# Second attention of a two-layer gated transformer block: two additions of odd tiles' sums and four additions of beta as accumulating transfers begun by GpSimd

## The chip, the cores and the metric

The kernel runs on one core of one Trainium2 chip. The metric is device microseconds of one execution; the times below are those of three runs of the kernel before. The profile is one further execution, taken by the hardware profiler.

## The reference, cut to what matters

The input x has 4 sequences of 512 tokens of 256 numbers, 2048 tokens in all. Four steps each add to x:

```python
x = x + tanh(g_xattn[0]) * L0_xattn(layernorm(x), ctx, ctx, ...)
x = x + tanh(g_ffn[0])   * L0_ffn(layernorm(x), ...)            # 8 experts, 2 for each token, and a shared one
x = x + tanh(g_xattn[1]) * L1_xattn(ctx, layernorm(x), ...)     # the second attention
x = x + tanh(g_ffn[1])   * L1_ffn(layernorm(x), ...)            # 8 experts, 2 for each token
```

The second attention is linear: k and v come from the 64 tokens of ctx, `kv = einsum('bthd,bthe->bhde', k, v)`, `att = einsum('bqhd,bhde->bqhe', q, kv) / sqrt(16)`, and it ends in a layer norm with parameters:

```python
return layer_norm(att + decoder_seq, ln_gamma, ln_beta)   # (y - mean) * rsqrt(var + 1e-5) * gamma + beta
```

## The kernel before, in words

Everything is written with explicit semaphores and no scheduler: each engine has its own program in order, and what stands first on an engine holds up all behind it. x lives on the chip as `x_sb`, a part of `x_arena`, 128 partitions by 16 tiles of 256 numbers. Work on it goes by batch b (one sequence, four tiles, `batch(b)`, 512 KB). A DMA of a batch moves 512 rows of 1 KB, four for each partition.

**Between the first expert stage and the second attention.** In the expert stage `ffn(0)` GpSimd adds each finished tile of 128 rows to a table in DRAM, by indirect accumulating DMAs (line L870): even tiles to `x_sum`, odd tiles to `odd_sum`. After its end, SyncE (SP) loads both tables back by batches: L787 brings `x_sum` into `x_sb`, L785 and L789 bring `odd_sum` into `odd_rows[b]` (parts of `work` for batches 0 and 1, of `raw` for 2 and 3). Behind them in SP's program stand three loads of 2 MB, `weights<-split_dram` (L791, 128 rows of 16 KB each), and then loads of ten units of weights for the second expert stage (L643, L644, rows of 2 KB and 1 KB); then the stores of the updated x (L683).

**The second attention** has these steps for each batch; the order in which VectorE (DVE) does them is written out by hand at the end of its program:

- `merge(b)` (L2238): x = x + odd_rows[b] for the whole batch, which then counts as ready (`ln_done`).
- `x_statistics(b)` (L2218, L2225, L2227, L2246): mean and variance of x for each token.
- TensorE transposes x (`turned1`, L1390), ScalarE copies it out (`read_out1`, L1707), TensorE multiplies by the folded keys and values (`attention1`, L1401) and adds the bias (`bias1`, L1406), ScalarE sums squares (`attended_squares`, L1693). TensorE's order is `attention1(b)`, `turned1(b+1)`, `bias1(b)`.
- `add_beta(b)` (L2251): x = x + beta, once TensorE has transposed the batch (`tp_done`); beta is the same row for all tokens.
- `scale_attended(b)` (L2258, L2259): attention times gamma, into `scaled`, and the variance for the norm.
- `add_attention1(b)` (L2269): x = x + scaled * rstd, which needs the beta of the batch (`beta_ready`) and marks x updated.
- `router_moments(b)` (L2218 again) and `shift1(b)` (L2233): the norm for the router of the second expert stage, and then ScalarE's `norm_router` (L1675).

GpSimd's only part is `mid_roots`, a power of 4 numbers per partition (L928 with exponent 0.5, L930 with -0.5), 12 times, in the order `MID_NORMS = [0, 1, 2, 4, 3, 5, 8, 6, 9, 7, 10, 11]`. Numbers 0 to 3 are the norms of x for batches 0 to 3, numbers 4 to 7 those of the attention, numbers 8 to 11 those for the router. The last is followed by the routing, and then by the second expert stage, `ffn(1)`.

Of the kernel before, what the change touches and what calls it, by code (L numbers as in the profile page):

```python
# [26 lines left out]
ALU = mybir.AluOpType  # L27
AX = mybir.AxisListType.X

P = 128  # L30
B, S, D = 4, 512, 256
# [4 lines left out]
TB = S // P  # L36
# [5 lines left out]
ROUTED = (2 * T + E * (P - 1)) // P  # L42
# [41 lines left out]
def build(nc, a, const, out):  # L84
    with ExitStack() as ctx:
# [12 lines left out]
        odd_sum = dram("odd_sum", [T + P, D], F32)  # L98
# [70 lines left out]
        work = sb("work", [P, 4096], F32)  # L169
# [66 lines left out]
        router_xln = [area.rearrange("p (t d) -> p t d", t=TB) for area in  # L236
                      (last_place[:, 0:1024], last_place[:, 1024:2048], *(weights[:, 0, :].bitcast(F32)[:, at:at + 1024] for at in (2048, 3072)))]
        router_xlnT = last_place[:, 2048:4096].rearrange("p (k c s) -> p k c s", k=2, c=DC)
        odd_rows = [area.rearrange("p (t d) -> p t d", t=TB) for area in (work[:, 2048:3072], work[:, 3072:4096], raw[:, 0, :], raw[:, 1, :])]
        scaled = raw[:, :, :].rearrange("p k (t d) -> p k t d", t=TB)  # L240

        diag = work[:, 0:1024].rearrange("p (k t r) -> p k t r", k=2, t=TB)
# [262 lines left out]
        def half_no(b, h):  # L505
            return 2 * b + h + 1
# [9 lines left out]
        def norm1(kind, b):  # L516

            return B * kind + b
# [85 lines left out]
        def batch_of(rows, b):  # L604
            return rows[b * S:(b + 1) * S, :].rearrange("(t p) d -> p t d", p=P)
# [3 lines left out]
        def _(sp):  # L609
# [173 lines left out]
            for b in range(B):  # L783
                if b == 0:
                    sp.dma_start(odd_rows[b], batch_of(odd_sum, b)).then_inc(in_x[b], 16)  # L785
                    sp.wait_ge(added[0], 16 * (ROUTED + 1) // 2)
                sp.dma_start(x_sb[:, TB * b:TB * b + TB, :], batch_of(x_sum[0], b)).then_inc(in_x[b], 16)  # L787
                if b:
                    sp.dma_start(odd_rows[b], batch_of(odd_sum, b)).then_inc(in_x[b], 16)  # L789
            for p in range(1, 4):  # L790
                sp.dma_start(weights[:, SHARED - p, :], split_dram[:, SLOT * (p - 1):SLOT * p]).then_inc(slots_in, 16)  # L791
# [21 lines left out]
        def _(pool):  # L813
# [110 lines left out]
            def mid_roots(i, after):  # L924

                pool.wait_ge(var1_ready, after)
                if i < B:
                    nc.gpsimd.tensor_tensor(mid_shift[:, i, :], mid_rstd[:, i, :], plus_half, ALU.pow).then_inc(rstd1_ready, 1)  # L928
                else:
                    nc.gpsimd.tensor_tensor(mid_rstd[:, i, :], mid_rstd[:, i, :], minus_half[:, :], ALU.pow).then_inc(rstd1_ready, 1)  # L930

            nc.gpsimd.memset(plus_half, 0.5).then_inc(consts_ready, 1)
            pool.wait_ge(consts_ready, 6)
            for count, i in enumerate(MID_NORMS):
                mid_roots(i, count + 1)
                if i == norm1(2, B - 2):
                    pool.wait_ge(shift_ready, B - 1)
                    router_rows_low(0)
# [5 lines left out]
        def _(pe):  # L944
# [437 lines left out]
            folded(2)  # L1382

            def turned1(b, h):
                pe.wait_ge(ln_done, 2 * B + 2 * b + 2)
                if b:
                    pe.wait_ge(xlnT_ready, half_no(b - 1, h))
                for c in range(DC):
                    for t in range(2):
                        m = nc.tensor.transpose(half_ps(h)[:, c, t * P:t * P + P], x_sb[:, TB * b + 2 * h + t, c * P:c * P + P], ident)  # L1390
                m.then_inc(tp_done, 1)
# [379 lines left out]
        def _(dve):  # L1771
# [106 lines left out]
            def batch(b):  # L1878
                return x_sb[:, TB * b:TB * b + TB, :]
# [355 lines left out]
            def merge(b):  # L2235

                dve.wait_ge(in_x[b], 48)
                V.tensor_tensor(batch(b), batch(b), odd_rows[b], ALU.add).then_inc(ln_done, 2)  # L2238

            def x_statistics(b):  # L2240

                dve.wait_ge(ln_done, 2 * B + 2 * b + 2)
                statistics1(lambda t: x_sb[:, TB * b + t, :], 0)
                variance1(0, b)
                dve.wait_ge(var1_ready, MID_NORMS.index(norm1(0, b)) + 1)
                V.tensor_scalar(mid_shift[:, norm1(1, b), :], mid_rstd[:, norm1(0, b), :], EPS, None, ALU.mult)  # L2246

            def add_beta(b):

                dve.wait_ge(tp_done, B + half_no(b, 1))  # L2250
                V.tensor_tensor(batch(b), batch(b), beta.unsqueeze(1).broadcast_to([P, TB, D]), ALU.add).then_inc(beta_ready, 1)  # L2251

            def scale_attended(b):

# [6 lines left out]
            def add_attention1(b):  # L2261

                i = norm1(1, b)
                dve.wait_ge(attended, TB * (b + 1))
                dve.wait_ge(rstd1_ready, rstd1_count(1, b))
                dve.wait_ge(beta_ready, b + 1)
                for t in range(TB):
                    x_tile = x_sb[:, TB * b + t, :]
                    V.scalar_tensor_tensor(x_tile, scaled[:, b % 2, t, :], mid_rstd[:, i, t:t + 1], x_tile, ALU.mult, ALU.add).then_inc(x_updated, 1)  # L2269
# [22 lines left out]
            x_statistics(0)  # L2292
            merge(1)
            x_statistics(1)
            merge(2)
            add_beta(0)
            x_statistics(2)
            merge(3)
            scale_attended(0)
            x_statistics(3)  # L2300
            add_attention1(0)
            add_beta(1)
            scale_attended(1)
            router_moments(0)
            add_attention1(1)
            add_beta(2)
            shift1(0)
            scale_attended(2)
            router_moments(1)
            add_attention1(2)  # L2310
            add_beta(3)
            shift1(1)
            scale_attended(3)
            router_moments(2)
# [32 lines left out]
```

## Time and profile before

| | before |
|---|---|
| median of three runs | 704.62 us |
| the three runs | 701.89, 704.62, 709.42 us |
| the profiled execution's own time | 705.09 us |
| its span, first to last instruction | 702.1 us |
| mean granted TensorE clock | 0.982 |
| DVE busy | 450.4 us, 64% of the span |
| GpSimd (POOL) busy | 300.2 us, 43% |
| the second attention, merge(0) to the last router moments | 411.4 to 449.1 us |

The profiled execution's time is 3.0 us more than its span: what lies outside the first and last instruction. Times of the trace count from the start of the span. "POOL" is GpSimd, "SPq" the instructions by which SyncE begins transfers, "ISA" and "BN_STATS" names of the instruction lists.

### The profile page before, as it was taken

To read this page: it belongs to the slowest core of one execution; us is meant where nothing else is said; L and a number is where in the kernel's file an instruction comes from. 1 tells how busy PE (TensorE), PEld (TensorE's weight loads), DVE (VectorE), ACT (ScalarE), POOL (GpSimd) and SP (SyncE) were. 2 spreads that over 40 slices of the span, in tenths; PEclk is the share of its full clock that TensorE was granted. 3 is DMA by queue.
4 is the path that set the end of the run, shared out by engine and by line. 5 is a ranking of instruction groups with operands and counts; after the bars stand their busy time and mean duration, and the time that the engine had idled before them with its cause. 6 is when DMAs were issued, how large, how long until landed. Compare 5 with 4: busy or idle time off the path is not lost.

```text
span 702.1 us, 21726 instructions
## 1 busy us (share of the span) xinstructions
PE 672.2 (96%) x7504; PEld 573.2 (82%) x7505; DVE 450.4 (64%) x1150; ACT 453.4 (65%) x1150; POOL 300.2 (43%) x221
## 2 busy tenths in 40 slices
PE   6999999999899999999999999999999999999992
PEld 4533766788799899989999988767999999999992
DVE  4866664758688766676654579865986545544541
ACT  3565776555399787777756558734987666666560
POOL 1102443445527655555554323302455555555431
PEclk9999999999999999999999999879999999999997
DMA  8973021236189766989866399953644444544431
GB/s 275 377 269 100 1 31 59 64 99 234 56 265 261 131 141 140 235 211 238 220 152 112 49 295 410 373 183 94 146 77 74 76 77 76 87 68 77 78 48 22
DMA packets 110678, 104.96 MB, mean 149 GB/s; under 512 B 53067, under 2 KB 96085, under 8 KB 109734
## 3 DMA queue, kind: packets, MB, share of 16 engines
q1 hardware_dynamic: 95126, 83.27, 39.0%
q0 software_dynamic: 14976, 20.58, 19.0%
q8 instruction: 23, 0.38, 0.2%
q10 hardware_dynamic: 528, 0.52, 0.2%
q14 instruction: 25, 0.20, 0.1%
HBM read 64.84 MB, written 28.23 MB: 133 GB/s over the span
## 4 chain that ended last, share of the span: by engine, by line
PE 72%; DVE 10%; DMA 7%; ACT 4%; issue 3%; POOL 2%; SPq 1%; POOLq 0%; DVEq 0%; ACTq 0%
PE bank L1278 9%; PE bank L1280 9%; PE bank L1279 9%; PE bank L1291 9%; PE bank L1293 8%; PE bank L1292 8%; PE bank L965 3%; DMA x_arena<-token_rows,gather_now 2%; PE bank L1017 2%; DMA out<-x_arena,add_now 2%; PE bank L1019 1%; PE bank L1018 1%; DMA x_arena<-x_arena 1%; PE bank L1166 1%; PE bank L1168 1%
## 5 line engine op out<-in xcount | busy, mean ns | idle before, releaser
L1627 ACT ACTIVATE work<-bank,b_cols 128x128 f32<-128x128 f32 x624 | 178.7, 387 | 129.3 <-PE bank L1280 126.8
L1278 PE MATMUL bank<-x_arena,weights 128*128 128x128 f16 x1248 | 213.1, 219 | 1.9 <-issue 1.0
L1280 PE MATMUL bank<-x_arena,weights 128*128 128x128 f16 x1248 | 213.1, 219 | 0.0
L1279 PE MATMUL bank<-x_arena,weights 128*128 128x128 f16 x1248 | 213.1, 219 | 0.0
L2120 DVE TENSOR_TENSOR work<-work 128x512 f16<-128x512 f32 x156 | 101.1, 690 | 111.8 <-ACT work L1635 111.7
L1291 PE MATMUL bank<-weights,work 128*128 x624 | 170.2, 273 | 1.5 <-issue 1.4
L1293 PE MATMUL bank<-weights,work 128*128 x624 | 170.1, 273 | 0.0
L1292 PE MATMUL bank<-weights,work 128*128 x624 | 170.1, 273 | 0.0
L848 POOL DMA_INDIRECT x_arena<-token_rows,gather_now x78 | 84.3, 1080 | 137.7 <-DVE gather_now L2114 90.9
L1278 PEld LDWEIGHTS bank<-x_arena,weights 128*128 x1248 | 122.1, 98 | 3.8 <-issue 2.4
L1279 PEld LDWEIGHTS bank<-x_arena,weights 128*128 x1248 | 122.1, 98 | 0.8
L1280 PEld LDWEIGHTS bank<-x_arena,weights 128*128 x1248 | 122.1, 98 | 0.0
L870 POOL DMA_INDIRECT out<-x_arena,add_now x39 | 63.5, 1628 | 82.8 <-DMA out<-x_arena,add_now 36.4
L1635 ACT ACTIVATE work<-work 128x512 f16<-128x512 f32 x156 | 92.2, 663 | 0.0
L842 POOL TENSOR_TENSOR weights<-weights 128x512 f16<-128x512 f32 x31 | 45.6, 1475 | 61.2 <-ACT weights L1528 61.1
L1291 PEld LDWEIGHTS bank<-weights,work 128*128 128x128 f16 x624 | 61.0, 98 | 10.0 <-issue 3.2
L1293 PEld LDWEIGHTS bank<-weights,work 128*128 128x128 f16 x624 | 61.1, 98 | 7.0
L1292 PEld LDWEIGHTS bank<-weights,work 128*128 128x128 f16 x624 | 61.1, 98 | 6.1
L1855 DVE SCALAR_TENSOR_TENSOR weights<-weights 128x1024 f16<-128x1024 f32 x42 | 53.1, 1284 | 8.2 <-ACT weights L1508 8.0
L1522 ACT ACTIVATE weights<-bank,b_cols 128x256 f32<-128x256 f32 x64 | 26.8, 471 | 31.7 <-PE bank L1168 29.7
L1508 ACT ACTIVATE weights<-weights 128x1024 f16<-128x1024 f32 x42 | 45.0, 1130 | 0.0
L870 POOL DMA_INDIRECT x_sum<-x_arena,add_now x20 | 39.3, 1965 | 11.4 <-issue 7.8
(247 smaller groups left out, 1171.1 us busy)
## 6 DMA issues: line engine op xcount, KB each, us to landing
weights<-in_L_ffn_W SPq DMA_DIRECT2D x76, 256.0 KB, 7.0
raw<-in_L_ffn_W SPq DMA_DIRECT2D x44, 256.0 KB, 4.4
split_dram<-row_arena SPq DMA_DIRECT2D x12, 512.0 KB, 5.9
weights<-split_dram SPq DMA_DIRECT2D x3, 2048.0 KB, 16.8
odd_sum<-padding_row SPq DMA_DIRECT2D x1, 2176.0 KB, 13.0
token_rows<-row_arena SPq DMA_DIRECT2D x1, 2072.0 KB, 7.0
weights<-in_L_ffn_sW SPq DMA_DIRECT2D x8, 256.0 KB, 7.2
x_sum<-x_arena SPq DMA_DIRECT2D x4, 512.0 KB, 3.8
```

The source lines that it names most:

```text
L848: nc.gpsimd.indirect_dma_start(out=rows_in_words[:, k, :], out_offset=None, in_=token_rows[n], in_offset=bass.IndirectOffsetOnAxis(ap=gath ...
L870: nc.gpsimd.indirect_dma_start(out=sums, out_offset=bass.IndirectOffsetOnAxis(ap=add_now[:, k:k + 1], axis=0), in_=y_sb[:, k, :], in_offse ...
L1278: nc.tensor.matmul(o, w1_at[f][c][0].block(), hi, start=c == 0, stop=False)
L1279: nc.tensor.matmul(o, w1_at[f][c][0].block(), lo, start=False, stop=False)
L1280: m = nc.tensor.matmul(o, w1_at[f][c][1].block(), hi, start=False, stop=c == DC - 1)
L1291: nc.tensor.matmul(y_ps[k], lo, w2_at[f].block(), start=f == 0, stop=False)
L1292: nc.tensor.matmul(y_ps[k], hi, w2_at[f].block(), start=False, stop=False)
L1293: m = nc.tensor.matmul(y_ps[k], hi, w2_low_at[f % 2].block(), start=False, stop=f == FC - 1)
L1627: m = nc.scalar.activation(hid[:, k, f * P:f * P + P], h_ps[k][half][:, g * P:g * P + P], ACT.Gelu, bias=b1_cols[n][:, f, bass.ds(e, 1)], ...
L1635: nc.scalar.activation(hid_hi[:, k, f], hid[:, k, f], ACT.Copy).then_inc(hi_done[n], 1)
L1855: V.scalar_tensor_tensor(split_to(n, u, 1), raw_at(n, u), W_SCALE, split_to(n, u, 0), ALU.mult, ALU.subtract).then_inc(split_lo, 1)
L2120: V.tensor_tensor(hid_lo[:, k, f], hid[:, k, f], hid_hi[:, k, f], ALU.subtract).then_inc(hid_ready[half][n], 1)
```

## The change

For batches 2 and 3, SP no longer loads `odd_sum` into `raw`, and `merge(2)` and `merge(3)` are gone from DVE. GpSimd begins a transfer in their place (`add_odd`) that reads `odd_sum` from DRAM and adds it to x in `x_sb`. For all four batches, `add_beta` leaves DVE, and GpSimd begins a transfer that adds beta, broadcast over the batch's four tiles, to x in `x_sb`. Batches 0 and 1 keep `merge` on DVE. `x_statistics(2)`, `x_statistics(3)`, `turned1(2, h)` and `turned1(3, h)` wait until the transfer for their batch has landed (`added_odd`), `add_attention1(b)` until beta's has (`beta_ready`). GpSimd itself waits: `add_odd(3)` until `add_odd(2)` has landed, `add_beta(b)` until `add_beta(b-1)` has.

```diff
@@ SP
-                if b:
+                if b == 1:
                     sp.dma_start(odd_rows[b], batch_of(odd_sum, b)).then_inc(in_x[b], 16)
@@ GpSimd
+            def add_odd(b):
+                pool.wait_ge(added_odd, 16 * (ROUTED // 2 + b - 2))
+                pool.wait_ge(in_x[b], 32)
+                nc.gpsimd.dma_start(x_sb[:, TB * b:TB * b + TB, :], batch_of(odd_sum, b), accum_op=ALU.add).then_inc(added_odd, 16)
+
+            def add_beta(b):
+                pool.wait_ge(var1_ready, MID_NORMS.index(norm1(0, b)) + 1)
+                pool.wait_ge(tp_done, B + half_no(b, 1))
+                if b:
+                    pool.wait_ge(beta_ready, 16 * b)
+                nc.gpsimd.dma_start(x_sb[:, TB * b:TB * b + TB, :], beta.unsqueeze(1).broadcast_to([P, TB, D]), accum_op=ALU.add).then_inc(beta_ready, 16)
+
             for count, i in enumerate(MID_NORMS):
                 mid_roots(i, count + 1)
+                if i == norm1(0, 0):
+                    add_odd(2)
+                if i == norm1(0, 1):
+                    add_odd(3)
+                    add_beta(0)
+                if i == norm1(1, 0):
+                    add_beta(1)
+                if i == norm1(0, 3):
+                    add_beta(2)
+                if i == norm1(1, 1):
+                    add_beta(3)
@@ TensorE, turned1(b, h); the same in x_statistics(b) on DVE
-                pe.wait_ge(ln_done, 2 * B + 2 * b + 2)
+                if b < 2:
+                    pe.wait_ge(ln_done, 2 * B + 2 * b + 2)
+                else:
+                    pe.wait_ge(added_odd, 16 * (ROUTED // 2 + b - 1))
@@ DVE, add_attention1(b)
-                dve.wait_ge(beta_ready, b + 1)
+                dve.wait_ge(beta_ready, 16 * (b + 1))
@@ DVE, the order written out by hand
             merge(1)
             x_statistics(1)
-            merge(2)
-            add_beta(0)
             x_statistics(2)
-            merge(3)
             scale_attended(0)
             x_statistics(3)
             add_attention1(0)
-            add_beta(1)
             scale_attended(1)
             router_moments(0)
             add_attention1(1)
-            add_beta(2)
             shift1(0)
             scale_attended(2)
             router_moments(1)
             add_attention1(2)
-            add_beta(3)
```

On GpSimd, from its first power of the second attention (L928) to its last four, the list of instructions changes as follows. L938 is `add_odd`, L946 `add_beta`, `picks` the place where beta lies.

```order
 L932 MEMSET places 128x4
-L928 TENSOR_TENSOR lg<-lg,places 128x4 x3
+L928 TENSOR_TENSOR lg<-lg,places 128x4
+L938 DMA x_arena<-odd_sum 128x4x256
+L928 TENSOR_TENSOR lg<-lg,places 128x4
+L938 DMA x_arena<-odd_sum 128x4x256
+L946 DMA x_arena<-picks 128x4x256
+L928 TENSOR_TENSOR lg<-lg,places 128x4
 L930 TENSOR_TENSOR lg<-lg,minus_half 128x4
+L946 DMA x_arena<-picks 128x4x256
```

Six transfers now stand between the powers; behind these rows come two more of L946 with one power ahead of each, and only then the powers for the router, numbers 8, 6, 9, 7, 10 and 11 of `MID_NORMS`.

On DVE, from the end of `x_statistics(1)` on, before (L2238 is `merge(2)`, L2251 `add_beta(0)`, the four rows from L2218 are `x_statistics(2)`, the next L2238 is `merge(3)`, L2258 is in `scale_attended(0)`):

```order
L2246 TENSOR_SCALAR lg<-lg 128x4
L2238 TENSOR_TENSOR x_arena<-x_arena,raw 128x1024
L2251 TENSOR_TENSOR x_arena<-x_arena,picks 128x1024
L2218 BN_STATS ln_stats<-x_arena 128x6 x4
L2225 BN_AGGR r_a<-ln_stats 128x2 x4
L2227 TENSOR_SCALAR lg<-r_a 128x4
L2246 TENSOR_SCALAR lg<-lg 128x4
L2238 TENSOR_TENSOR x_arena<-x_arena,raw 128x1024
L2258 TENSOR_TENSOR raw<-bank,padding_row 128x512 x2
```

and in the changed kernel, where the same steps have the lines L2277, L2246, L2253, L2255, L2277 and L2284:

```order
L2277 TENSOR_SCALAR lg<-lg 128x4
L2246 BN_STATS ln_stats<-x_arena 128x6 x4
L2253 BN_AGGR r_a<-ln_stats 128x2 x4
L2255 TENSOR_SCALAR lg<-r_a 128x4
L2277 TENSOR_SCALAR lg<-lg 128x4
L2284 TENSOR_TENSOR raw<-bank,padding_row 128x512 x2
```

`x_statistics(2)` now stands directly behind `x_statistics(1)`, and no other work of DVE lies between.

## Rows read from the trace of the kernel before

**Rows 1.** The page: the span, DVE, and 40 slices with clock and DMA share.

```profile
span 702.1 us, 21726 instructions
PE 672.2 (96%) x7504; PEld 573.2 (82%) x7505; DVE 450.4 (64%) x1150; ACT 453.4 (65%) x1150; POOL 300.2 (43%) x221
PEclk9999999999999999999999999879999999999997
DMA  8973021236189766989866399953644444544431
```

**Rows 2.** The chain that ended last, 413 to 450 us: start, us, what.

```profile
423.81 0.53 issue
424.34 0.67 DVE raw L2258
...
434.71 0.54 DVE x_arena L2251
...
440.74 1.22 DVE x_arena L2251
...
446.96 2.08 ACT weights L1675 x4
```

**Rows 3.** The timeline of DVE: start, us, line, operation, idle before.

```profile
418.15 1.25 DVE L2238 TENSOR_TENSOR x_arena<-x_arena,raw 128x1024 f32<-128x1024 f32 x1
419.32 1.21 DVE L2251 TENSOR_TENSOR x_arena<-x_arena,picks 128x1024 f32<-128x1024 f32 x1
420.45 1.40 DVE L2218 BATCH_NORM_STATS2 ln_stats<-x_arena 128x6 f32<-128x256 f32 x4
...
435.84 0.16 DVE L2233 SCALAR_TENSOR_TENSOR lg<-r_a,lg 128x4 f32<-128x4 f32 x1
...
440.74 1.22 DVE L2251 TENSOR_TENSOR x_arena<-x_arena,picks 128x1024 f32<-128x1024 f32 x1
441.88 0.16 DVE L2233 SCALAR_TENSOR_TENSOR lg<-r_a,lg 128x4 f32<-128x4 f32 x1
...
445.18 1.67 DVE L2269 SCALAR_TENSOR_TENSOR x_arena<-raw,lg,x_arena 128x256 f32<-128x256 f32 x4
```

**Rows 4.** The timeline of GpSimd: the first power, and the first for the router.

```profile
414.79 2.10 POOL L928 TENSOR_TENSOR lg<-lg,places 128x4 f32<-128x4 f32 x1 [9.69 <-DVE lg L2227]
...
433.26 1.21 POOL L930 TENSOR_TENSOR lg<-lg,minus_half 128x4 f32<-128x4 f32 x1 [0.93 <-DVE lg L2227]
```

**Rows 5.** SP's line L787, loads of x_sum by batch: from issue to landing.

```profile
L787 SPq DMA_DIRECT2D x_arena<-x_sum x4: 377/508/1306, 407.3 to 410.1; - x4
DMA to landing us min/median/max: 4.0/6.0/8.7
```

**Rows 6.** SP's line L791, the three loads of 2 MB: from issue to landing.

```profile
L791 SPq DMA_DIRECT2D weights<-split_dram x3: 432/434/1417, 413.1 to 415.0; - x3
DMA to landing us min/median/max: 13.4/16.8/21.4
```

**Rows 7.** GpSimd's line L870 from 520 to 700 us, 128 rows of 1 KB each.

```profile
L870 POOL DMA_INDIRECT out<-x_arena,add_now x35: 1549/1577/2026, 520.1 to 693.2; - x35
DMA to landing us min/median/max: 3.7/4.1/4.5
```

**Rows 8.** DMA queues, 694 to 696 us, a piece of one such L870: packets, MB, share.

```profile
q0 software_dynamic: 85, 0.09, 37.8%
```

**Rows 9.** DMA queues, 415.5 to 417 us: the plain loads of rows of 1 KB.

```profile
q1 hardware_dynamic: 525, 0.52, 109.8%
```

**Rows 10.** DMA queues, 432 to 434 us: rows of 16 KB.

```profile
DMA packets 49, 0.79 MB, mean 397 GB/s; under 512 B 0, under 2 KB 0, under 8 KB 0
q1 hardware_dynamic: 48, 0.79, 94.2%
```

**Rows 11.** DMA queues, 433 to 442 us: loads of units of weights.

```profile
q1 hardware_dynamic: 2205, 3.28, 102.8%
```

**Rows 12.** Windows: us, busy time of each engine, PEclk, DMA share, GB/s.

```profile
440.00:447.00 7.00, 6.84 (x52) 5.32 (x51) 6.93 (x23) 6.61 (x15) 2.73 (x3) 1.00 1.07 366
447.00:455.00 8.00, 6.73 (x38) 4.99 (x38) 5.97 (x17) 5.05 (x9) 3.07 (x2) 0.79 1.08 376
455.00:466.00 11.00, 11.00 (x53) 8.84 (x52) 6.22 (x33) 5.24 (x9) 0.00 (x0) 0.53 0.24 88
```

More of the change, by code:

```diff
@@ L238, in build @@
         router_xlnT = last_place[:, 2048:4096].rearrange("p (k c s) -> p k c s", k=2, c=DC)
-        odd_rows = [area.rearrange("p (t d) -> p t d", t=TB) for area in (work[:, 2048:3072], work[:, 3072:4096], raw[:, 0, :], raw[:, 1, :])]
+        odd_rows = [area.rearrange("p (t d) -> p t d", t=TB) for area in (work[:, 2048:3072], work[:, 3072:4096])]
         scaled = raw[:, :, :].rearrange("p k (t d) -> p k t d", t=TB)
@@ L2240, in x_statistics @@
             def x_statistics(b):
-                dve.wait_ge(ln_done, 2 * B + 2 * b + 2)
+                if b < 2:
+                    dve.wait_ge(ln_done, 2 * B + 2 * b + 2)
+                else:
+                    dve.wait_ge(added_odd, 16 * (ROUTED // 2 + b - 1))
                 statistics1(lambda t: x_sb[:, TB * b + t, :], 0)
@@ L2246, in x_statistics @@
                 V.tensor_scalar(mid_shift[:, norm1(1, b), :], mid_rstd[:, norm1(0, b), :], EPS, None, ALU.mult)
-            def add_beta(b):
-                dve.wait_ge(tp_done, B + half_no(b, 1))
-                V.tensor_tensor(batch(b), batch(b), beta.unsqueeze(1).broadcast_to([P, TB, D]), ALU.add).then_inc(beta_ready, 1)
             def scale_attended(b):
```

## The prediction, made before the changed kernel had run

> **What bounds the kernel now.** I read the page first: TensorE is busy for most of the span, so a change to DVE can only matter where DVE is waited for [rows 1]. The chain of waits gives that place. From 424.34 to 446.8 us it runs on DVE almost alone, and among its pieces stand additions of beta, L2251; only then does ScalarE take over (L1675) [rows 2]. So DVE bounds this stretch, and each instruction removed from it is worth its own step. The timeline of DVE gives that step: `add_beta(3)` starts at 440.74 and its successor at 441.88, 1.14 us; the merge of batch 2 costs 1.17 us in the same way [rows 3]. Before 424 the chain runs on TensorE and ScalarE; there DVE has a few us to spare. The other resource is the DMA engines: their share stays at 9 tenths or more from about 407 to 450 us [rows 1], and the windows from 440 to 455 show 1.07 and 1.08 of 16 engines' time [rows 12]. They are full just where the change asks them for more.
>
> **What the change removes.** Six DVE instructions, 6 x 1.15 = 6.9 us of work. Three of them, the additions of beta for batches 1 to 3, lie in the stretch that DVE bounds: 3 x 1.14 = 3.4 us. The two merges and beta of batch 0 end before 424.34 and are off the chain. So the gain is 3.4 us at most. SP also loses two loads of 512 rows. A plain row takes 109.8% x 1.5 x 16 / 525 = 0.050 us of an engine's time [rows 9], so the queue of SP is 2 x 512 x 0.050 / 16 = 3.2 us shorter, and what stands behind starts earlier by that.
>
> **What it adds: a chain of landings.** The program of GpSimd makes four transfers wait for each other, whatever DVE does. `add_odd(2)` is issued after the first power, which ends at 414.79 + 2.10 = 416.9 [rows 4]; its x has landed by then (the loads of x_sum take 6.0 us from an issue at about 409) [rows 5]. `add_odd(3)` waits for its landing, `add_beta(0)` goes out right behind, `add_beta(1)` waits for that to land, `add_beta(2)` for the next, `add_beta(3)` for the one after. The power number 8, which `shift1(0)` on DVE needs, stands behind `add_beta(3)` on GpSimd. So `shift1(0)` can't begin before 416.9 + four landings + the issue of `add_beta(3)` + one power. An issue I take at 1.6 us, the time of the nearest row, L870 [rows 7] (it has a fourth of the rows; SP spends 0.4 to 1.3 on the same shape [rows 5], four times L870 would be 6.3), and a power at 1.2 [rows 4]: 2.8 us.
>
> From `shift1(0)` to `add_attention1(3)` DVE took 445.18 - 435.84 = 9.34 us, 8.2 without one addition [rows 3]. The changed kernel is not slower as long as `shift1(0)` begins by 445.18 - 8.2 = 437.0, that is as long as the four landings sum to 437.0 - 2.8 - 416.9 = 17.3 us.
>
> **The price of a landing.** No row shows an accumulating transfer of 512 rows. L870 with 128 rows takes 4.1 us from issue to landing [rows 7], and a row of it 37.8% x 2 x 16 / 85 = 0.142 us of an engine [rows 8]; 8 rows for each engine are 1.1 us, so 3.0 us are fixed. Below, a row into the chip's own memory could cost no more than a plain one, 0.050. I take 0.10, half way, for the direction differs from that of either. With 32 rows for each engine: 3.0 + 3.2 = 6.2 us alone (4.6 and 7.5 at the ends). A landing as good as free is excluded: the shortest load of the same size took 4.0 [rows 5].
>
> They are not alone. A row of 16 KB holds an engine for 94.2% x 2 x 16 / 48 = 0.63 us [rows 10], one of the unit loads 102.8% x 9 x 16 / 2205 = 0.067 on average [rows 11]. The 2 MB loads are 384 / 16 = 24 such rows for each engine, 15.1 us. The last of them landed at 415.0 + 21.4 = 436.4 [rows 6], so their data moved from about 419.5 to 435; with 3.2 us less ahead it will be 416.3 to 431.4. `add_odd(2)` comes into the middle of that. I assume that an engine takes one row of each queue in turn.
>
> The Trainium skill, "DMA: Bandwidth & Descriptors", section "Queues, rings and completion order", says that each engine goes round its queue rows at packet granularity, a packet being several descriptors. With four 1 KB rows for a turn `add_odd(2)` would come out near 428 and not 436.5; no row of this case shows the two sizes together, and my sum doesn't use it.
>
> **The sum.** `add_odd(2)`: first rows at 416.9 + 1.6 = 418.5; 20 rows of 16 KB are left for each engine, 20 x (0.63 + 0.10) = 14.6, to 433.1; its other 12 rows alternate with unit loads, 12 x 0.17 = 2.0; completion 3.0 - 1.6 = 1.4: landed at 436.5. `x_statistics(2)`, which began at 420.45 [rows 3], waits for this with all of DVE behind it, and `turned1(2)` with `bias1(1)` behind it. `add_odd(3)`: 3.0 + 32 x 0.17 = 8.4, to 444.9. `add_beta(0)`: 64 rows from the same start, 3.0 + 64 x 0.17 = 13.9, to 450.4. `add_beta(1)`: the unit loads (5 MB, about 14 us of the engines, stretched by ours) are nearly over, 7.2, to 457.6. `add_beta(2)`: 6.2, to 463.8. Then 2.8: `shift1(0)` at 466.6, `add_attention1(3)` at 474.8 and not 445.18, 29.6 us later. What DVE needs for batch 0 and 1 in between (statistics 2.3, scale 1.3, addition 1.6, moments 2.2 us or so) fits between those landings. Behind `add_attention1(3)` the kernel is unchanged and waits for it by the same chain [rows 2]. The profiled execution took 705.1 us, 0.5 more than the median of the runs shown: 705.1 + 29.6 = 734.7, **735 us**.
>
> TensorE will stand idle where it was busy. Its clock was at 1.00 to 447, then 0.79 and 0.53 in the next windows [rows 12], part of the time at 1.2 of 2.4 GHz, after lighter work. More idle time ahead may lengthen or shift this; 11 us at half speed are worth up to 5 us, which I keep for the range.
>
> **Rivals.**
>
> 1. *The transfers run as if alone.* q0 gets its turns at once. With 0.10 for a row: landings 6.2, 9.4 (64 rows), 6.2, 6.2, sum 28.0; `add_attention1(3)` at 416.9 + 28.0 + 2.8 + 8.2 = 455.9, +10.7, 716 us. With 0.142: 7.5, 12.1, 7.5, 7.5, +17.3, 722 us. Against it: the full DMA engines [rows 12].
> 2. *The landings are short, and DVE's gain stays.* The mechanism is the chain of four landings on GpSimd; it decides at a sum of 17.3 us. With a row at 0.050 and no company the sum is 4.6 + 6.2 + 4.6 + 4.6 = 20.0, +2.7, 708 us; below 17.3 the time falls, and with 13.9 or less all 3.4 us are had, 701.7 us. Against it: the fastest plain load of this size, 4.0 us, and L870 with a fourth of it, at least 3.7 [rows 5, 7].
>    The Trainium skill, same page, section on the anatomy of a DMA begun by GpSimd, gives 2.0 us and the bytes at 436 GB/s for one such transfer. By that a landing would be 3.2 us, an estimate by that page, and this rival would hold; the traces have it longer.
> 3. *Starved.* The engines serve SP's queue first. Then nothing of `add_odd(2)` moves until the 16 KB rows and the unit loads are through, 416.3 + 15.1 + 14.3 = 445.7, instead of 418.5; on top of 17.3: +44, 749 us.
> 4. *The change doesn't do what it says:* the transfers land while DVE waits for something else anyway. That asks for `add_odd(2)` by about 422, within 5 us; it is a part of rival 2.
>
> **Chances.** The forecast (one row in turn, +20 to +40) 0.60; rival 1 (+8 to +20) 0.20; rival 2 with 4 (-3.5 to +8) 0.14; rival 3 (+40 and more) 0.06. From rival 2 0.02 fall to faster by over 1% (7 us, more than its mechanism gives, so only by a mistake of mine) and 0.11 to within 1%; the rest is slower, 0.87. One per cent is about what a measurement of this kernel tells from no change. The range leaves out most of rival 2 and the end of rival 3: 712 to 748.
>
> **What the profile after would show.** DVE's idle time before `x_statistics(2)` (L2246), put down to the transfer into x_arena: some 18 us if the sum is right, under 6 in rival 1. GpSimd's waits before each L946. `shift1(0)` (L2261) directly behind power number 8, with DVE idle before it. The landings of L938: first near 20 us, second near 8; of L946 near 14, 7, 6. The 16 KB rows beginning some 3 us earlier. The prediction is wrong if q0's rows cost far less beside q1's than one turn each, if the instruction on GpSimd takes many us for 512 rows, or if a stage ahead of `ffn(1)` had slack that I don't see.

## The result, and the profile after

The changed kernel takes 735.42 us (median; 731.26 to 742.04), the kernel before beside it 703.25 us (701.41 to 709.42). The ratio is 1.045, with a 95% interval of 1.0345 to 1.0555. The profiled execution took 733.74 us with a span of 731.9 us, against 705.1 and 702.1 before. The forecast was 735 us. Medians here and below are of all timed executions; two of e2's four and one each of e4's and e9's lie over 1.5% above the fastest of the same kernel.

The page of the changed kernel, its totals, beside [rows 1]:

```profile
PE 675.2 (92%) x7504; PEld 575.3 (79%) x7505; DVE 444.1 (61%) x1144; ACT 451.4 (62%) x1150; POOL 305.6 (42%) x227
```

DVE has 6 instructions fewer and is busy for 6.3 us less, nearly the 6.9 us that were counted. TensorE is busy for 3 us more. Neither says where 30 us went. The timeline of GpSimd does (start, us, line, operation, and in brackets the idle time before it with what ended that):

```profile
413.95 2.10 POOL L928 TENSOR_TENSOR lg<-lg,places 128x4 f32<-128x4 f32 x1 [10.02 <-DVE lg L2255]
416.36 1.42 POOL L938 DMA_DIRECT2D x_arena<-odd_sum  x1 [0.31 <-issue]
...
436.41 1.34 POOL L938 DMA_DIRECT2D x_arena<-odd_sum  x1 [17.56 <-DMA x_arena<-odd_sum]
437.24 1.82 POOL L946 DMA_DIRECT2D x_arena<-picks  x1
...
452.11 1.31 POOL L946 DMA_DIRECT2D x_arena<-picks  x1 [11.01 <-DMA x_arena<-picks]
...
459.11 1.32 POOL L946 DMA_DIRECT2D x_arena<-picks  x1 [4.63 <-DMA x_arena<-picks]
...
465.18 1.31 POOL L946 DMA_DIRECT2D x_arena<-picks  x1 [3.69 <-DMA x_arena<-picks]
466.00 1.55 POOL L930 TENSOR_TENSOR lg<-lg,minus_half 128x4 f32<-128x4 f32 x1
```

The six transfers are L938 (`add_odd`) and L946 (`add_beta`). Four of the six wait for the landing of the one ahead. The last row is power number 8. DVE is behind them (same columns):

```profile
436.14 1.41 DVE L2246 BATCH_NORM_STATS2 ln_stats<-x_arena 128x6 f32<-128x256 f32 x4 [18.70 <-DMA x_arena<-odd_sum]
...
446.75 1.41 DVE L2246 BATCH_NORM_STATS2 ln_stats<-x_arena 128x6 f32<-128x256 f32 x4 [7.11 <-DMA x_arena<-odd_sum]
...
451.66 1.67 DVE L2295 SCALAR_TENSOR_TENSOR x_arena<-raw,lg,x_arena 128x256 f32<-128x256 f32 x4 [2.68 <-DMA x_arena<-picks]
...
461.57 1.67 DVE L2295 SCALAR_TENSOR_TENSOR x_arena<-raw,lg,x_arena 128x256 f32<-128x256 f32 x4 [5.04 <-POOL lg L930]
...
467.58 0.16 DVE L2261 SCALAR_TENSOR_TENSOR lg<-r_a,lg 128x4 f32<-128x4 f32 x1 [4.34 <-POOL lg L930]
```

These are `x_statistics(2)` and `(3)`, `add_attention1(0)` and `(1)`, and `shift1(0)`. Their five waits sum to 37.9 us; before, DVE went through the same place almost without a wait [rows 3]. The fourth and fifth name a power on GpSimd, but the power itself stood behind an `add_beta` that had waited for a landing. The chain of waits over 414 to 470 us shows this without the detour. Its longest pieces:

```profile
418.86 17.54 issue
...
437.24 14.29 DMA x_arena<-picks
...
452.11 6.44 DMA x_arena<-picks
...
459.11 5.51 DMA x_arena<-picks
```

The first piece is called "issue" because the chain found no releaser for it; the row of the engine (17.56 us until DMA x_arena<-odd_sum) names it. This took the place of [rows 2], where the chain ran on DVE.

The queues (q0 carries GpSimd's transfers, q1 those of SP), 442 to 450 us, with `add_beta(0)` and `add_odd(3)` in flight, and 462 to 464.5 us, with `add_beta(2)` in flight and almost nothing beside it (packets, MB, share of 16 engines):

```profile
q0 software_dynamic: 888, 0.89, 68.9%
q1 hardware_dynamic: 893, 1.14, 48.2%
```

```profile
q0 software_dynamic: 366, 0.36, 100.8%
q1 hardware_dynamic: 83, 0.08, 9.4%
```

One row of q0 goes for one of q1, and alone a row of q0 takes 100.8% x 2.5 x 16 / 366 = 0.110 us of an engine, where 0.10 was assumed. That is 32 x 0.110 = 3.5 us for each engine, and `add_beta(2)` landed 5.5 us after its issue, so 2.0 us are the rest, where 3.0 were taken. Beside the rows of 16 KB, 420 to 430 us, the count and the two queues:

```profile
DMA packets 486, 4.01 MB, mean 401 GB/s; under 512 B 32, under 2 KB 255, under 8 KB 255
q1 hardware_dynamic: 263, 3.78, 90.4%
q0 software_dynamic: 223, 0.23, 14.1%
```

Of 486 packets 255 are under 2 KB: q0's 223 and 32 small ones. The other 231 are rows of 16 KB, so again one row of q0 goes for one of them, and q0 gets 14% of the engines.

### The profile page after: what moved, and what is told of

Read it like the earlier page. It is cut to its first block, busy times and chain, and to the rows that moved or that the text cites. A ratio compares the mean times of both kernels' runs of the same rounds, so it can differ in the third digit from the quotient of the medians.

```text
span 731.9 us, 21728 instructions
## 1 busy us (share of the span) xinstructions
PE 675.2 (92%) x7504; PEld 575.3 (79%) x7505; DVE 444.1 (61%) x1144; ACT 451.4 (62%) x1150; POOL 305.6 (42%) x227
## 4 chain that ended last, share of the span: by engine, by line
PE 68%; DMA 11%; DVE 7%; issue 7%; ACT 3%; POOL 3%; SPq 1%; DVEq 0%; ACTq 0%; POOLq 0%
PE bank L1305 9%; PE bank L1303 8%; PE bank L1304 8%; PE bank L1316 8%; PE bank L1317 8%; PE bank L1318 8%; DMA x_arena<-picks 4%; DMA x_arena<-token_rows,gather_now 2%; PE bank L990 2%; PE bank L1042 2%; DMA x_arena<-x_arena 2%; PE bank L1044 1%; PE bank L1043 1%; PE bank L1191 1%; PE bank L1193 1%
## 5 line engine op out<-in xcount | busy, mean ns | idle before, releaser
L1655 ACT ACTIVATE work<-bank,b_cols 128x128 f32<-128x128 f32 x624 | 176.5, 381 | 134.2 <-PE bank L1305 124.7
L870 POOL DMA_INDIRECT out<-x_arena,add_now x39 | 63.6, 1632 | 80.7 <-DVE x_arena L2165 35.0
L870 POOL DMA_INDIRECT x_sum<-x_arena,add_now x20 | 37.1, 1855 | 11.8 <-issue 8.2
## 6 DMA issues: line engine op xcount, KB each, us to landing
weights<-split_dram SPq DMA_DIRECT2D x3, 2048.0 KB, 17.8
odd_sum<-padding_row SPq DMA_DIRECT2D x1, 2176.0 KB, 13.9
```

The costliest lines, as they stand in the source:

```text
L870: nc.gpsimd.indirect_dma_start(out=sums, out_offset=bass.IndirectOffsetOnAxis(ap=add_now[:, k:k + 1], axis=0), in_=y_sb[:, k, :], in_offse ...
L1655: m = nc.scalar.activation(hid[:, k, f * P:f * P + P], h_ps[k][half][:, g * P:g * P + P], ACT.Gelu, bias=b1_cols[n][:, f, bass.ds(e, 1)], ...
```

## The experiments

Every kernel below was compared with the kernel before on the same chip. Its median there was 701.77, 701.41 and 701.37 us in the three groups e1 to e4, e5 to e8 and e9 to e11; the ratio of the row "after" is against the 703.25 us above. The kernels reach this stage at different times, 408.5 to 415.2 us in their profiled executions, so "between" counts from `merge(0)`, the first merge on DVE, to `add_attention1(3)`, both read from DVE's timeline. "To gelu" goes on from there to the first gelu of the expert stage behind (the row `work<-bank,b_cols` of ScalarE), and "clock" is the granted clock over that second stretch in the windows view. For e1 none is given, since that stretch holds a wait of another kind there. Below, "the stage" is the first stretch.

| kernel | median us | ratio (95%) | merge(0) | add_attention1(3) | between | to gelu | clock |
|---|---|---|---|---|---|---|---|
| before | | | 411.36 | 445.18 | 33.8 | 38.1 | 0.78 |
| after | 735.42 | 1.045 (1.0345 to 1.0555) | 410.52 | 475.80 | 65.3 | 35.4 | 0.92 |
| e1 loads later | 728.81 | 1.036 (1.028 to 1.0441) | 415.20 | 458.82 | 43.6 | 49.8 | |
| e2 rows of 2 KB | 736.41 | 1.051 (1.0432 to 1.0587) | 410.44 | 474.15 | 63.7 | 32.3 | 0.95 |
| e3 merges alone | 723.98 | 1.0327 (1.0262 to 1.0391) | 408.49 | 464.87 | 56.4 | 32.4 | 1.00 |
| e4 beta alone | 730.74 | 1.0374 (1.027 to 1.0478) | 410.55 | 470.30 | 59.8 | 38.1 | 0.78 |
| e5 own semaphores | 719.46 | 1.0239 (1.0192 to 1.0285) | 411.31 | 462.33 | 51.0 | 38.1 | 0.78 |
| e6 e5 and e2 | 709.99 | 1.0119 (1.0084 to 1.0155) | 410.66 | 454.25 | 43.6 | 32.7 | 1.00 |
| e7 GpSimd adds | 702.72 | 1.0006 (0.9982 to 1.0031) | 413.90 | 448.25 | 34.4 | 35.3 | 0.85 |
| e8 no beta | 700.82 | 0.9981 (0.9952 to 1.001) | 411.90 | 443.31 | 31.4 | 40.2 | 0.79 |
| e9 after again | 739.60 | 1.0521 (1.0451 to 1.0591) | 412.82 | 478.04 | 65.2 | 37.8 | 0.80 |
| e10 rows of 8 KB | 735.40 | 1.0465 (1.04 to 1.053) | 411.65 | 477.70 | 66.1 | 37.7 | 0.80 |
| e11 power first | 730.65 | 1.0402 (1.0339 to 1.0466) | 411.65 | 473.57 | 61.9 | 35.6 | 0.86 |

**e1, the loads later.** The three loads of 2 MB, and all of SP's queue behind them, wait for the last `add_beta`.

```diff
+            sp.wait_ge(beta_ready, 64)
             for p in range(1, 4):
                 sp.dma_start(weights[:, SHARED - p, :], split_dram[:, ...
```

> The changed kernel, with SP holding back its loads of 2 MB and of units until the last transfer of beta has landed, so that the six accumulating transfers meet no rows of SP's queue. Theory A (an accumulating row waits one row of SP's queue for each of its own, and the four landings in a chain set the time): landings of about 6.5, 6.5 with beta 0 some 3 us behind, 6.5, 6.5, so add_attention1(3) starts near 457 us against 475.8 in the changed kernel and 445.2 before: 12 us slower than before, if the later loads aren't waited for. Theory B (an accumulating transfer of 512 rows is slow by itself the first time, whatever runs beside it): the first landing stays near 20 us and the kernel 30 us slower than before. Theory C (the loads come too late then and the second expert stage waits for weights): landings as in A, but 20 us or more slower than before, with the wait in the second expert stage.

GpSimd's timeline:

```profile
421.04 1.42 POOL L939 DMA_DIRECT2D x_arena<-odd_sum  x1 [0.31 <-issue]
...
427.13 1.34 POOL L939 DMA_DIRECT2D x_arena<-odd_sum  x1 [3.59 <-DMA x_arena<-odd_sum]
...
436.16 1.31 POOL L947 DMA_DIRECT2D x_arena<-picks  x1 [4.34 <-PE bank L1419]
...
442.19 1.32 POOL L947 DMA_DIRECT2D x_arena<-picks  x1 [3.65 <-DMA x_arena<-picks]
...
448.19 1.31 POOL L947 DMA_DIRECT2D x_arena<-picks  x1 [3.62 <-DMA x_arena<-picks]
```

`add_odd(2)` landed 5.8 us after its issue instead of 19.8. The last two steps, from issue to issue, are 6.0 us each. So the company of SP's transfers made the long landings, as in theory A. The stage shrank by 21.7 us, and only 6 to 7 us of this reached the median, for SP's queue was now late. GpSimd's first gather of the next stage (L849) waited 37.2 us for token rows (`token_rows<-row_arena`) to land. The store of these rows stands behind 24 unit loads and the stores of x in SP's queue and went out at 488.82. This is theory C. The first gelu came at 508.59, 2.6 us before that of the changed kernel (511.22) instead of 17.0 (the 21.7, less 4.7 by which the stage began later here). Half of this run answers the question that was asked, and the other half is a wait that the experiment itself made.

**e2, rows of 2 KB.** The same 6 MB in 24 loads whose rows are an eighth as long; TensorE's wait for them counts 24 landings instead of 3.

```diff
-                sp.dma_start(weights[:, SHARED - p, :], split_dram[:, SLOT * (p - 1):SLOT * p]).then_inc(slots_in, 16)
+                for k in range(8):
+                    sp.dma_start(weights[:, SHARED - p, 1024 * k:1024 * (k + 1)], ...
```

> The changed kernel, with each of the three loads of 2 MB cut into eight loads of 256 KB, so that SP's rows are 2 KB and not 16 KB; bytes and their place in SP's queue stay. Theory A (turns by rows): the first landing falls from 20 to about 9 us, the second stays near 9, beta 0 lands near 14, then 9 and 9 since the engines stay full for longer; add_attention1(3) near 468 us, 23 us slower than before, 7 us faster than the changed kernel. Theory D (the engines share by bytes or time, not by rows): first landing stays near 20 us, the kernel 30 us slower than before.

GpSimd's timeline, and the queues from 419 to 426 us:

```profile
416.29 1.42 POOL L939 DMA_DIRECT2D x_arena<-odd_sum  x1 [0.32 <-issue]
...
427.84 1.34 POOL L939 DMA_DIRECT2D x_arena<-odd_sum  x1 [9.06 <-DMA x_arena<-odd_sum]
```

```profile
q1 hardware_dynamic: 929, 1.69, 70.1%
q0 software_dynamic: 467, 0.48, 42.1%
```

The landing fell from 19.8 to 11.3 us, though no byte less was moved: the length of the other queue's rows sets it. It fell by less than forecast, since more than one row of 2 KB goes for one of q0 here: 102 of q1's 929 rows are under 512 B, and the other 827 stand to 467 as 1.8 to 1. The Trainium skill ("DMA: Bandwidth & Descriptors", "SWDGE vs HWDGE vs iDMA") prefers packets of at most 4096 B, which would fit two rows of 2 KB; the rows of the result section don't fit it, where one row of 1 KB or so goes for one (893 to 888), and the 1.2 rows of 8 KB in e10 don't either. What decides this is open. The gain didn't last: SP's bytes were only moved later, `add_beta(0)` landed 14.9 us after its issue and `add_beta(1)` 10.7. The stage is 1.6 us shorter in all.

The median is no better than that of the change, yet the profiled execution (727.66) was 6 us faster. The mean granted clock of each timed execution tells these apart. For e2 the four are 727.66 us at 0.977, 733.84 at 0.964, 738.98 at 0.959 and 740.38 at 0.955. For the changed kernel they are 731.26 at 0.972, 733.74 at 0.970, 737.10 at 0.963 and 742.04 at 0.953, and e9, the same kernel, has 736.85 and 737.10 at 0.963. At like clocks e2 is 2 to 3 us faster, about what its stage shows; the rest of the 6 us goes with the clock.

**e3 and e4, one part alone.** e3 has the merges as transfers and beta on DVE; e4 the other way round, on the kernel before. e3's edit in short:

```diff
                     add_odd(3)
-                    add_beta(0)
-                if i == norm1(1, 0):
-                    add_beta(1)
...
             x_statistics(1)
+            add_beta(0)
             x_statistics(2)
```

> Only the part with the odd tiles' sums: batches 2 and 3 by accumulating transfers, beta added by DVE as before. Theory A (the landings of a chain): x_statistics(3) can begin only with the second landing, near 446 us, and from there DVE needs 18 us to add_attention1(3) as before: near 467 us, 22 us slower than before. Theory E (each part costs its share and the two add up to 30 us, four landings split two and two): about 15 us slower.

> Only the part with beta: four accumulating transfers, each begun after the one before has landed; the merges of batches 2 and 3 stay on DVE and SP's four loads as before. Theory A: beta 0 is issued near 419 us and now it is the one that meets the rows of 16 KB, landing about 22 us later near 441; then 8 and 8 us; the power for shift1(0) near 459, add_attention1(3) near 468: 22 us slower than before. Theory E (each part costs its share of 30 us): about 15 us slower. If a transfer within the chip's own memory isn't held up by rows of SP's queue, about 5 us slower.

DVE in e3, then in e4:

```profile
434.12 1.41 DVE L2239 BATCH_NORM_STATS2 ln_stats<-x_arena 128x6 f32<-128x256 f32 x4 [17.55 <-DMA x_arena<-odd_sum]
...
444.67 1.41 DVE L2239 BATCH_NORM_STATS2 ln_stats<-x_arena 128x6 f32<-128x256 f32 x4 [7.05 <-DMA x_arena<-odd_sum]
```

```profile
439.16 1.67 DVE L2280 SCALAR_TENSOR_TENSOR x_arena<-raw,lg,x_arena 128x256 f32<-128x256 f32 x4 [13.54 <-DMA x_arena<-picks]
```

The stage is 22.6 us longer in e3 and 26.0 in e4, and 31.5 with both, nearer to the 22 of theory A than to the 15 of theory E. In e4 `add_beta(0)` was issued at 418.72 and landed by 439.16, after 20.4 us, although beta and x are both on the chip: what is held up is not the reading from DRAM. The prices don't add up, since whichever transfer goes first meets the rows of 16 KB, and the other then comes later into an emptier queue.

**e5, own semaphores.** In the change, `add_odd(3)` waits for the landing of `add_odd(2)` and each `add_beta` for the one ahead because they count on one semaphore. Here each has its own or an idle one, and only `add_beta(3)`, which shares with `add_beta(0)`, still has a landing to wait for; that one had come before.

```diff
             def add_odd(b):
-                pool.wait_ge(added_odd, 16 * (ROUTED // 2 + b - 2))
                 pool.wait_ge(in_x[b], 32)
-                nc.gpsimd.dma_start(..., accum_op=ALU.add).then_inc(added_odd, 16)
+                nc.gpsimd.dma_start(..., accum_op=ALU.add).then_inc(odd_sem[b][0], 16)
...
-                if b:
-                    pool.wait_ge(beta_ready, 16 * b)
+                if b == 3:
+                    pool.wait_ge(beta_ready, 16)
```

> The changed kernel, with no landing on GpSimd's path: each transfer has a semaphore of its own, and GpSimd begins it in the same place without waiting for the one before to land. Theory A (the chain of landings costs, the engines' rows less): the first landing stays near 436 us, the others follow from one queue without a pause, odd 3 near 442, beta 0 near 447, and add_attention1(3) starts near 463 and not 475.8: 17 us slower than before. Theory F (the DMA engines' work alone sets it, and waiting for a landing costs nothing): as the changed kernel, 30 us slower than before.

GpSimd, then DVE:

```profile
416.85 1.42 POOL L940 DMA_DIRECT2D x_arena<-odd_sum  x1
...
419.08 1.59 POOL L940 DMA_DIRECT2D x_arena<-odd_sum  x1
419.90 2.07 POOL L948 DMA_DIRECT2D x_arena<-picks  x1
```

```profile
436.83 1.41 DVE L2248 BATCH_NORM_STATS2 ln_stats<-x_arena 128x6 f32<-128x256 f32 x4 [18.57 <-DMA x_arena<-odd_sum]
...
441.45 1.41 DVE L2248 BATCH_NORM_STATS2 ln_stats<-x_arena 128x6 f32<-128x256 f32 x4 [1.12 <-DMA x_arena<-odd_sum]
```

The first landing is as long as ever (20 us), the others hide behind it. The stage is 14.3 us shorter than in the change, so this is what the chain of waits on GpSimd costs; 17.2 us over the kernel before stay, nearly all of it the first landing.

**e6, both.** e5 with e2's loads.

> Both: own semaphores, and the loads of 2 MB cut into rows of 2 KB. Theory A (turns by rows, and a chain of landings): odd 2 lands near 425 us, odd 3 near 431, beta 0 near 437, the rest before DVE needs it by a few us at most; add_attention1(3) near 454: 9 us slower than before. If either part of the theory is wrong, it is no faster than the better of the two single edits.

The stage is 43.6 us, 21.7 shorter than in the change, and the ratio 1.0119. With landings unchained, shorter rows of the other queue pay. It is the best of the versions that keep all six transfers, and still slower than the kernel before: DVE waits 10 us for the first transfer and 6 for the others.

**e7, GpSimd adds by itself.** The kernel before, where GpSimd computes the additions of beta for batches 0 to 2; the fourth stays on DVE.

```diff
+            def add_beta(b):
+                pool.wait_ge(tp_done, B + half_no(b, 1))
+                pool.wait_ge(var1_ready, MID_NORMS.index(norm1(0, b)) + 1)
+                nc.gpsimd.tensor_tensor(x_sb[...], x_sb[...], beta..., ALU.add).then_inc(beta_ready, 1)
```

> The kernel before, with beta of batches 0, 1 and 2 added by GpSimd itself (an instruction of 128 x 1024, no transfer), and beta of batch 3 by DVE. GpSimd waits for nothing but its own order. If DVE bounds the stretch from 424 to 447 us, two additions of 1.14 us leave it: 2.3 us faster than before. Rival: an addition of 3 us or so on GpSimd delays the powers behind it, and DVE's additions and GpSimd's run slower beside each other: no gain, or up to 3 us slower.

GpSimd, then DVE at the same time:

```profile
421.65 4.84 POOL L938 TENSOR_TENSOR x_arena<-x_arena,picks 128x1024 f32<-128x1024 f32 x2
```

```profile
424.24 2.29 DVE L2257 TENSOR_SCALAR lg<-lg 128x4 f32<-128x4 f32 x1
426.44 1.21 DVE L2249 TENSOR_TENSOR x_arena<-x_arena,raw 128x1024 f32<-128x1024 f32 x1
...
430.68 1.68 DVE L2238 TENSOR_SCALAR lg<-r_a 128x4 f32<-128x4 f32 x1
```

No gain. An addition takes GpSimd 2.4 us, twice DVE's time, and while one runs a DVE instruction on 4 columns lasts 2.29 us instead of 0.17; it ends as GpSimd's pair of additions ends, at 426.5. A second one (L2238) lasts 1.68 us instead of 0.17 beside the third addition. The two hold-ups cost DVE 3.6 us, as much as three additions of 1.14 us had taken (3.4). Not every instruction is held: BATCH_NORM_STATS2, which began at 421.98 beside the first addition, took its usual 1.41 us. The Trainium skill ("SBUF — State Buffer", "SBUF: two separate sides") has a port that DVE and GpSimd share as an exclusive lock; the trace agrees, with 2.29 us beside 0.17.

**e8, no beta at all.** The kernel before, with the four additions of beta left out of the computation. It gives the most that taking them off DVE could give.

> The kernel before without any addition of beta in the second attention: this part of the computation is left out. It measures the most that the change could have gained on the side of beta. Expected 3.4 us faster than before (three additions of 1.14 us in the stretch that DVE bounds); rival: less than 1 us, if ScalarE or TensorE stands right behind DVE there.

`add_attention1(3)` comes 2.4 us earlier, counted from `merge(0)`, and the ratio is 0.9981, not to be told from 1. ScalarE shows how little of it goes on, in e8 and then in the kernel before:

```profile
446.92 2.06 ACT L1675 ACTIVATE weights<-x_arena,lg 128x256 f32<-128x256 f32 x4
```

```profile
446.96 2.08 ACT L1675 ACTIVATE weights<-x_arena,lg 128x256 f32<-128x256 f32 x4 [0.18 <-DVE lg L2233]
```

Before, L1675 waited 0.18 us for DVE. Without beta it waits for nothing. Counted from `merge(0)` it begins 0.6 us earlier (35.0 instead of 35.6), and the first gelu 0.4 us earlier. The chain of waits of e8 names what took over as the bound (start, us, what):

```profile
444.81 0.64 PE bank L1422 x4
445.48 0.60 ACT weights L1713
...
447.02 1.97 ACT weights L1675 x4
```

Ahead of these rows, from 420 to 439 us, it runs on TensorE without a gap (`turned1`, `bias1` and `attention1`, L1390, L1406 and L1401), where [rows 2] had DVE. So TensorE and ScalarE both stand just behind DVE.

**e9, the change once more,** unaltered, for the spread.

> The changed kernel once more, unaltered, on the same chip and in the same rounds as the next two: 30 us slower than before, 735 us or so. It is there because the first timing of the kernel with rows of 2 KB (736 us) didn't show the 6 us that its profiled execution did, and the changed kernel had been timed in other rounds.

The ratio is 1.0521 where the first timing of the same kernel gave 1.045, and the median 38 us above the kernel before where 30 were expected. The stage takes 65.2 us, as in the first profile (65.3). The span was 735.3 us, 3.4 more: the stage began 2.3 us later, the stretch behind it took 2.4 more, and later stages gave 1.3 back. That part goes with the clock (0.80 instead of 0.92 over the stretch).

**e10, rows of 8 KB.** As e2, with halves: six loads.

```diff
+                for k in range(2):
+                    sp.dma_start(weights[:, SHARED - p, 4096 * k:4096 * (k + 1)], ...
```

> The changed kernel, with each load of 2 MB cut in two, so that SP's rows are 8 KB. First landing by rows taken in turn: an 8 KB row holds an engine for half of 0.63, 0.31 us, so 3.0 + 32 x (0.31 + 0.10) = 16 us, between the 20 us with 16 KB and the 11 us with 2 KB. If the engines share by time, or if the loads' own order mattered and not the row, it stays near 20 or falls to 11. Time of the kernel: some 2 us below that of the changed kernel, at the edge of what can be told.

```profile
417.48 1.42 POOL L939 DMA_DIRECT2D x_arena<-odd_sum  x1 [0.30 <-issue]
...
435.55 1.34 POOL L939 DMA_DIRECT2D x_arena<-odd_sum  x1 [15.57 <-DMA x_arena<-odd_sum]
```

DVE began `x_statistics(2)` at 435.28, 17.8 us after the issue, where 16 were expected. The queues from 420 to 430 us:

```profile
q1 hardware_dynamic: 463, 3.40, 84.0%
q0 software_dynamic: 338, 0.35, 21.3%
```

Of q1's rows 48 are under 512 B; the other 415 stand to 338 as 1.2 to 1, and not one for one as the expectation had it. So the landing is 19.8, 17.8 and 11.3 us for rows of 16, 8 and 2 KB, and 5.8 alone. The 2 us were lost again: from the issue of `add_beta(1)` to that of `add_beta(2)` it took 10.0 us (450.94 to 460.95) instead of 7.0. The median is that of the change.

**e11, the power first.** `add_beta(3)` moves behind power number 8, so that `shift1(0)` doesn't wait for the landing of `add_beta(2)`.

```diff
-                if i == norm1(1, 1):
+                if i == norm1(2, 0):
                     add_beta(3)
```

> The changed kernel, with one thing moved on GpSimd: the power number 8, which shift1(0) needs, now stands ahead of add_beta(3) and so no longer waits for beta 2 to land. If that wait is what holds shift1(0) at 467.6 us, shift1(0) starts directly behind add_attention1(1), near 463, and add_attention1(3) near 471 (then held by beta 3's own landing, issued at 465): 4 us faster than the changed kernel. If DVE is held there by something else, nothing moves.

```profile
460.96 2.54 POOL L930 TENSOR_TENSOR lg<-lg,minus_half 128x4 f32<-128x4 f32 x2
466.21 1.30 POOL L946 DMA_DIRECT2D x_arena<-picks  x1 [2.70 <-DMA x_arena<-picks]
```

Two powers now go ahead of the last transfer, and the stage is 3.4 us shorter, where 4 were expected. The last link of the chain was the one that the prediction named.

## Why the prediction was right

**The chain.** It was to run over the landings of `add_odd(2)`, then `add_odd(3)` with `add_beta(0)` beside it, `add_beta(1)` and `add_beta(2)`, then over the issue of `add_beta(3)` and one power to `shift1(0)`. It did, link for link, and e5 and e11 each took a part of it away with the effect that it implies. Its terms, in us:

| term | predicted | measured |
|---|---|---|
| landing of `add_odd(2)` | 436.5 - 416.9 = 19.6 | 436.14 - 416.36 = 19.8 |
| landing of `add_odd(3)` | 8.4 | 446.75 - 436.41 = 10.3 |
| landing of `add_beta(0)` | 13.9 | 451.53 - 437.24 = 14.3 |
| landing of `add_beta(1)` | 7.2 | 458.54 - 452.11 = 6.4 |
| landing of `add_beta(2)` | 6.2 | 464.62 - 459.11 = 5.5 |
| issue and power | 2.8 | 467.58 - 465.18 = 2.4 |
| `shift1(0)` to `add_attention1(3)` | 8.2 | 475.80 - 467.58 = 8.2 |
| `add_attention1(3)` at | 474.8 | 475.80 |

Two things weren't counted: the hand-over from one landing to the next issue, 0.3 to 0.6 us each time, and the 0.8 us by which `add_beta(0)` went out behind `add_odd(3)` (the 13.9 us were counted from the issue of `add_odd(3)`; so counted it took 15.1). The two last landings were a little overpriced, by the fixed part of 3.0 us. The errors partly cancel. The rows of 16 KB were issued from 409.2 instead of 413.1 and the last of them landed at 434.1 instead of 436.4 (last issue and longest landing), about as the 3.2 us taken from SP's queue had said.

**The turns.** One row of each queue in turn was an assumption, and it carried 13 us. It is shown for rows of 16 KB (231 to 223), and by e1, which removed the other queue and with it 14 us of the landing. The packet rule weighed in the prediction, four rows of q0 in a turn, would have given 428; the landing came at 436.1. For other sizes of q1's rows the assumption is too simple, as e2 and e10 show. A row of q0 costs 0.110 us alone, and a landing alone 5.4 to 5.8 (e1, and `add_beta(2)`), where 6.2 was forecast. The 3.2 us worked out by the page of the Trainium skill ("DMA: Bandwidth & Descriptors", on the anatomy of a DMA begun by GpSimd) are not seen here.

**The gain.** This step was mis-sized. "The gain is 3.4 us at most" took each of three additions as worth its whole step. e8 gave 2.4 us up to `add_attention1(3)` and, at the end, 0.2% with an interval that holds 0, about 1.3 us or none. The prediction had a row that hints at it, ScalarE taking over at 446.96 [rows 2], and didn't ask how far behind DVE the other engines were; with 2.4 us less on DVE, what follows on ScalarE came only 0.6 us earlier. For the forecast it didn't matter; it makes rival 2 worse than it was priced: e8 suggests that even with free landings the kernel would hardly have become faster. (The merges stayed in e8, so this isn't shown for them.)

**The other rivals.** Rival 1 (+8 to +20) is what remains when the landings meet no company, and e1 is close to its stage (+9.8 us, counted from `merge(0)`). Rival 3 is excluded by the queues' rows: q0 moved 0.23 MB beside q1 from 420 to 430 us. Rival 4 fails by 14 us.

**To the end.** Behind `add_attention1(3)` the kernel was taken to be unchanged. It isn't constant: that stretch lasted 38.1 us in the profiled execution before and 35.4 in that after, which gave back 2.7 of the stage's 31.5. The stage also began 0.8 us earlier, and 1.9 us came behind the first gelu. In all, the span grew by 29.8 us and the predicted shift was 29.6.

The medians differ by 32.2, and by 38.2 in e9's rounds. The forecast added its shift to the profiled execution's 705.1 us, which is 1.9 us above the median of the kernel before beside it (703.25) and 3 to 4 above those of the later groups. From 703.25 us it would have come to 732.9. The agreement to 1 us is therefore partly luck, and the range of 712 to 748 is the fair measure.

**What stays open.** Why TensorE's clock falls behind this stage in some executions and not in others wasn't settled; more idle time ahead, which the prediction kept up to 5 us for, didn't go with a lower clock in the profiled executions (the change had 0.92 and, in e9, 0.80; before 0.78). Nor does the windows view in steps of 10 us show a simple link: in the kernel before TensorE was busy for 9.2 us of 440 to 450 at full clock, and the next 10 us were at 0.58; in e4 it stood idle from 450 to 460 at 0.67, had 0.65 and 0.86 in the next two steps, and 0.50 from 480 to 490, where it was busy throughout. What decides how many rows a queue gets in a turn is open too. And no run has a plain transfer begun by GpSimd beside the rows of 16 KB, so it isn't known whether the addition has a part in the long landing or only the turns of the queues.

## What to carry to other kernels

Before moving an addition from an engine to an accumulating transfer, ask what is in the DMA engines at that moment: its landing was 6 us alone and 20 beside rows of 16 KB, for the same 512 KB, and the engine's addition took 1.2. If several such transfers are begun one after the other, give each a semaphore of its own, as one shared counter makes each wait for a whole landing, and with it whatever stands behind on that engine (14 us here). And before taking work off the engine that bounds a stretch, look how far the next one is behind; leaving out the whole work, as in e8, shows the most there is to gain.

## What the runs showed of the hardware

- An accumulating transfer of 512 rows of 1 KB into the chip's memory takes GpSimd 1.3 to 2.1 us to begin (2.07 in e5) and lands after 5.4 to 5.8 us with little or nothing beside it, and after 6.4 beside the plain rows of a store of x; a row takes 0.11 us of an engine, twice a plain row (0.050, [rows 9]).
- Its landing beside another queue depends on the length of that queue's rows: 19.8, 17.8 and 11.3 us for 16, 8 and 2 KB. For one row of its own, 1.0, 1.2 and 1.8 rows of the other queue go.
- A GpSimd addition of 128x1024 (2.4 us) held up DVE's instruction on 128x4: 2.29 us and not 0.17; it didn't hold up BATCH_NORM_STATS2 (1.41 us).
- The same router stretch takes 32 or 38 us, and this goes with TensorE's granted clock. Of the twelve executions with a clock in the table the stretch took 32.3 to 32.7 us at 0.95 to 1.00, 35.3 to 35.6 at 0.85 to 0.92, and 37.7 to 40.2 at 0.78 to 0.80. Two rows of the windows view, of e3 and of e4 (us, busy time of each engine, PEclk, DMA share, GB/s):

```profile
465.00:497.00 32.00, 26.88 (x214) 18.65 (x214) 25.61 (x97) 12.21 (x21) 6.58 (x6) 1.00 0.45 158
```

```profile
470.00:508.00 38.00, 36.04 (x221) 24.77 (x220) 26.03 (x101) 13.05 (x22) 6.46 (x6) 0.78 0.37 133
```

The work is the same (DVE 25.6 and 26.0 us), TensorE takes 26.9 us for it or 36.0. Its two levels are 2.4 and 1.2 GHz, so 0.78 is a part of the stretch at half clock. The DMA engines don't explain it: e6 had a DMA share of 0.86 and took 32.7 us, e4 0.37 and 38.1. An edit that is worth less than 6 us can't be judged here by one execution; the timed rounds are needed.
